# A two-layer MetaFormer block on one core: one weight load moved ahead of a prefill, narrower expert groups, a bias as one bf16 matmul, a row scale folded into the split

## The chip, the cores and the metric

The kernel runs on one core of a Trainium2 chip. The metric is the device time of one execution in microseconds, the median of several runs. The engines are called by their names: TensorE (PE in the profile; PEld is its weight load), VectorE (DVE), ScalarE (ACT), GpSimd (POOL) and SyncE (SP, which here only issues transfers). Each runs its own list of instructions in order and waits for the others by semaphores.

## The reference

The input is `x` of 4 x 512 x 16 x 16, that is T = 1024 tokens of C = 512 channels. There are two layers; each adds a mixing block and then a feed-forward block to the residual. What the change touches lies in layer 0:

```python
def _L0_conv_ref(x, w1, b1, w2, b2, w3, b3, alpha):   # x: layer norm over channels
    e1 = relu(einsum('dc,ncp->ndp', w1, xf) + b1[None, :, None])
    e2 = relu(einsum('dc,ncp->ndp', w2, xf) + b2[None, :, None])
    assembly = relu(einsum('oc,ncp->nop', w3, xf) + b3[None, :, None])
    attn = softmax(einsum('ndi,ndj->nij', e1, e2), axis=-1)
    return alpha[0] * einsum('ncj,nij->nci', xf, attn) + assembly

def _L0_ffn_ref(...):                                 # hidden_states: layer norm of the tokens
    x = rmsnorm(hidden_states, ln_weight)
    probs = softmax(x @ router_weight)                # 16 experts
    top_vals, top_idx = top_k(probs, 4)
    # every expert: silu(gate) * up, then down; the four best weighted by top_vals
    shared = (silu(x @ shared_gate_w) * (x @ shared_up_w)) @ shared_down_w
    return routed + shared
```

Each of the 1024 tokens goes to 4 of 16 experts, 4096 rows in all. An expert has gate and up weights of 512 x 2048 and down weights of 1024 x 512 in float32, 6 MB. Layer 1 (a channel gate, then quantized experts) is not touched by the change.

## The kernel before

**The head.** The tokens are normalised, transposed and embedded. Then a loop over eight tiles of 128 tokens runs on four engines at once. TensorE does for tile i, in this order: `scores(i + 1)`, `attention_T(i)` (transpose of the softmax, lines 1767 to 1774), `assemble(i)` (the w3 matmuls of line 1756 and the bias of line 1757, float32, a row of ones times `b3r`), and `attend(i)` (line 1782, which waits for ScalarE's copy of the transposed attention). From i = 5 on it also transposes rows for the router (`router_T`, line 1793) and makes their logits (line 1800). ScalarE does `soft(i + 1)` (the exponential, which waits for VectorE's row maximum, `s_nm`), `attT_out(i)` (line 744), then `shared_hi(i + 2)` for i up to 3: the shared expert's weights come in six pieces of 2048 columns through five slots of `stage`, and `shared_hi(c)` waits for piece c to land and writes its high float16 half. VectorE does `row_max(i + 1)` (line 1052), `add_assembly(i)`, `mix(i)` (line 1061), the statistics of the new row, `shared_lo(i)` (line 1040, the low half of piece i, which counts up `s_cv0`), after i = 3 and 5 a reciprocal square root (`ffn_scale`), and after i = 4, 5, 6 and 7 `two_rows`: for two tiles `ffn_rows` (subtract mean, times row scale `rs`, line 1071; times the norm weight, line 1073) and `rows_lo`. ScalarE's `rows_hi` (line 748) makes the high half of the same rows.

SyncE issues the loads in program order: x, w1, w2, w3, the shared pieces 0 to 4 (lines 451 and 455), six small parameters of layer 1 (lines 475 to 480), then, after `s_zr`, the prefill of `xs_rows` in device memory with a template row (line 482, counted by `s_zx`), then, after `s_cv0`, the shared piece 5 (line 455). `xs_rows` has room for every expert's group and for up to 32 overflow blocks. Then SyncE waits for `s_ord`, the order of the experts. ScalarE's queue issues six small loads at the start (line 700 on), counted by `s_par`.

**The windows.** Two windows of 256 tokens run the shared expert; in them VectorE also does the routing (`route_softmax` at line 1131 and on), in which experts are sorted by their number of tokens. GpSimd then scatters each token's row to `xs_rows`, to its expert's group (line 606). Sixteen windows follow, one for each expert in that order. The width of the window of rank r is fixed by `SIZES[r]`; a group with more tokens than that puts the rest in overflow blocks of 128, which a loop behind the last window runs one by one. In a window of n columns TensorE makes gate and up in four quarters, 192 matmuls of n columns (line 1860), and then the down product in blocks of 128 rows, 24 matmuls of 512 columns each (line 1870), or 24 that run in pairs for a last block of at most 64 rows (line 1880). During the window ScalarE and VectorE finish the quarters and turn the next expert's six pieces into float16 halves (lines 805 and 1270). SyncE loads the pieces of the expert after that through the same five slots, each after the slot's last conversion, and between pieces 4 and 5 the rows of its group (line 500). TensorE transposes those rows (`rows_T`, line 1850) after the second and the following quarters of the window before. GpSimd adds the results to `acc_rows` (line 615).

**The tail.** The sums are read back, and layer 1 follows.

Of the kernel before, what the change touches and what calls it, by code (L numbers as in the profile page):

```python
# [13 lines left out]
P = 128  # L14
# [4 lines left out]
def metaformer_kernel(nc, x, cw1, cb1, cw2, cb2, cw3, cb3, alpha, lnw, rw, gup, dwn, shg, shu, shd,  # L19
# [32 lines left out]
    SIZES = (320, 304, 304, 304, 288, 272, 272, 272, 256, 256, 256, 256, 240, 240, 240, 224)  # L52
# [19 lines left out]
    with ExitStack() as ctx:  # L72
# [3 lines left out]
        def sem(name):  # L76
            return ctx.enter_context(nc.semaphore(name))
# [39 lines left out]
        b3r = hT_f[0:1, 4 * C:5 * C]  # L117
# [186 lines left out]
        s_half = sem("s_half")  # L304
        s_over = sem("s_over")
# [134 lines left out]
        def _(sp):  # L440
# [36 lines left out]
            sp.dma_start(bn_s[:, 1, :], bnb.rearrange("(c p) -> p c", p=P), allow_slow_non_contiguous=True).then_inc(s_par1, 16)  # L477
            sp.dma_start(gnw_s[:, :], gnw.rearrange("(c p) -> p c", p=P), allow_slow_non_contiguous=True).then_inc(s_par1, 16)
# [5 lines left out]
            sp.wait_ge(s_cv0, 1)  # L484
            load_shared(5)
# [75 lines left out]
        def _(pool):  # L561
            step = [0]

            def link(ins):
                step[0] += 1
                ins.then_inc(s_cstep, 1)
                pool.wait_ge(s_cstep, step[0])
# [18 lines left out]
            pool.tensor_copy(zrow[:, 2 * C:XW].bitcast(F32)[:, E0:E0 + 1], slot[:, 0, 0:1]).then_inc(s_zr, 1)  # L586
            link(pool.memset(rtb[:, :], 0.0))
# [4 lines left out]
                           rtb[:, :].unsqueeze(1).to_broadcast([P, E1, C])).then_inc(s_zero, 16)  # L592

# [104 lines left out]
        def _(act):  # L698
# [47 lines left out]
            def rows_hi(i):  # L746
                act.wait_ge(s_xb, i + 1)
                act.copy(xbs[:, i, 0:C], xbf[i]).then_inc(s_xhi, 1)
# [241 lines left out]
        def _(dve):  # L990
# [74 lines left out]
            def ffn_rows(i):  # L1065

                if 2 <= i < LATE:
                    dve.wait_ge(s_xbp, i - 1)
                    dve.wait_ge(s_xhi, i - 1)
                    dve.wait_ge(s_xlo, i - 1)  # L1070
                link(dve.tensor_scalar(xbf[i], res[:, i, :], agg[:, i, 0:1], rs[:, 3, i:i + 1],
                                       ALU.subtract, ALU.mult))
                dve.tensor_tensor(xbf[i], xbf[i], lnw_b, ALU.mult).then_inc(s_xb, 1)

            def rows_lo(i):
                dve.wait_ge(s_xhi, i + 1)
                dve.tensor_tensor(xbs[:, i, C:2 * C], xbf[i], xbs[:, i, 0:C], ALU.subtract).then_inc(s_xlo, 1)
# [40 lines left out]
            def over_e(v):  # L1118
                return v.unsqueeze(2).to_broadcast([P, TT, E0])
# [11 lines left out]
            def route_softmax():  # L1131
                dve.wait_ge(s_lg, TT)
                dve.wait_ge(s_zero, 32)
                link(dve.tensor_reduce(rt8[:, 0, :], lg, AXX, ALU.max))
                dve.tensor_tensor(prob[:, :, :], lg, over_e(rt8[:, 0, :]), ALU.subtract).then_inc(s_sub, 1)
                dve.wait_ge(s_exp, 1)
                link(dve.tensor_reduce(rt8[:, 1, :], prob[:, :, :], AXX, ALU.add))
                link(dve.reciprocal(rt8[:, 2, :], rt8[:, 1, :]))
                link(dve.tensor_tensor(prob[:, :, :], prob[:, :, :], over_e(rt8[:, 2, :]), ALU.mult))
# [570 lines left out]
        def _(pe):  # L1710
# [41 lines left out]
            def assemble(i):  # L1752
                if i >= 2:
                    pe.wait_ge(s_asmd, i - 1)
                for c in range(CC):
                    pe.matmul(bank[4 + i % 2][:, :], xc[:, c, i * P:(i + 1) * P], w3T[c], start=(c == 0), stop=False)  # L1756
                pe.matmul(bank[4 + i % 2][:, :], ones[0:1, :], b3r, start=False, stop=True).then_inc(s_asm, 1)
# [368 lines left out]
```

## Time and profile before

| | |
|---|---|
| median of three runs | 1109.2 us (1108.84 to 1109.54) |
| the profiled execution | 1109.65 us |
| its span, first to last instruction | 1107.9 us |
| mean granted TensorE clock | 0.873 of full speed |
| TensorE busy | 896.8 us (81%) |
| VectorE busy | 670.8 us (61%) |
| ScalarE busy | 514.4 us (46%) |
| GpSimd busy | 201.1 us (18%) |
| HBM read and written | 145.88 MB and 48.20 MB |

Busy shares are means over stages with different limits. Times within the profile are microseconds from the first instruction; what an edit is worth is read in its own stage.

### The profile page before, as it was taken

What the parts mean: (1) busy time and instruction counts of PE and PEld (TensorE: products, weight loads), DVE (VectorE), ACT (ScalarE), POOL (GpSimd) and SP (SyncE); (2) the same over time, 40 slices, a digit from 0 to 9 for tenths busy, and PEclk for the clock granted to TensorE, in tenths of its full rate; (3) what the DMA queues carried; (4) which work ended last, traced back from release to release, by engine and by line L of the source; (5) the groups of instructions that cost most, each with busy time, mean ns of one, the idle gap of its engine ahead of it and who ended that gap; (6) DMA issues with size and microseconds to landing.
All of it is one profiled execution on the core that took longest, in us unless ns stands there. A gap on an engine that the chain in (4) does not pass through costs nothing.

```text
span 1107.9 us, 16231 instructions
## 1 busy us (share of the span) xinstructions
PE 896.8 (81%) x6131; PEld 614.4 (55%) x6135; DVE 670.8 (61%) x1286; ACT 514.4 (46%) x657; POOL 201.1 (18%) x199
## 2 busy tenths in 40 slices
PE   6863899999899999999999999999995223724653
PEld 4321477777556666766677677788783112701211
DVE  5352646835556566566656666556651886777973
ACT  4511241124546445455544555645442797425651
POOL 2000001066001110111111100011111000447554
PEclk8986889999999999999999999999998555656665
DMA  9994000544864765677567776677745354024128
GB/s 336 317 368 149 0 1 1 190 177 169 285 215 135 224 199 180 180 225 221 163 201 229 225 242 207 209 242 244 225 135 150 115 184 168 1 76 152 39 76 190
DMA packets 136786, 195.18 MB, mean 176 GB/s; under 512 B 10017, under 2 KB 85921, under 8 KB 136450
## 3 DMA queue, kind: packets, MB, share of 16 engines
q1 hardware_dynamic: 124544, 163.48, 44.6%
q0 software_dynamic: 11184, 30.33, 10.5%
q8 instruction: 51, 0.84, 0.3%
q10 hardware_dynamic: 978, 0.30, 0.1%
q14 instruction: 29, 0.24, 0.1%
HBM read 145.88 MB, written 48.20 MB: 175 GB/s over the span
## 4 chain that ended last, share of the span: by engine, by line
PE 57%; DVE 16%; DMA 8%; issue 6%; ACT 6%; POOL 3%; another core or an unknown queue 3%; SPq 1%; DVEq 0%; ACTq 0%; POOLq 0%
PE ps L1860 32%; PE ps L1870 15%; DMA xbs<-xs_rows 3%; DVE wbuf L1270 2%; ACT wbuf L805 2%; DMA area<-n_L_ffn_shared_up_w_dram 2%; PE ps L1880 2%; PE ps L1850 2%; PE ps L1782 2%; POOL xg_rows L670 1%; PE ps L1756 1%; DMA area<-og_rows,back 1%; DMA acc_rows<-xbs,slot 1%; POOL area L694 1%
## 5 line engine op out<-in xcount | busy, mean ns | idle before, releaser
L1860 PE MATMUL ps<-area,wbuf 128*128 128x256 f16 (+6 forms) x3840 | 449.3, 278 | 1.1 <-ACT area L795 1.1
L1860 PEld LDWEIGHTS ps<-area,wbuf 128*128 128x128 f16 x3840 | 375.0, 98 | 67.9 <-issue 3.4
L1270 DVE SCALAR_TENSOR_TENSOR wbuf<-area,wbuf 128x2048 f16<-128x2048 f32 x96 | 217.2, 2290 | 109.7 <-ACT wbuf L805 109.7
L1870 PE MATMUL ps<-wbuf,area 128*128 128x512 f16 (+2 forms) x960 | 211.2, 379 | 0.1
L805 ACT ACTIVATE wbuf<-area 128x2048 f16<-128x2048 f32 x96 | 179.9, 1905 | 0.0
L615 POOL DMA_INDIRECT acc_rows<-xbs,slot x40 | 65.5, 1638 | 513.2 <-DVE xbs L1303 348.2
L1870 PEld LDWEIGHTS ps<-wbuf,area 128*128 128x128 f16 (+2 forms) x960 | 96.0, 101 | 106.0 <-DVE area L1259 0.6
L1250 DVE SCALAR_TENSOR_TENSOR hbuf<-ps,sil 128x512 f32<-128x512 f32 (+6 forms) x112 | 61.5, 549 | 80.0 <-PE ps L1860 79.8
L776 ACT ACTIVATE sil<-ps 128x512 f32<-128x512 f32 (+6 forms) x112 | 53.8, 481 | 93.6 <-PE ps L1860 93.4
L783 ACT CAST area<-hbuf 128x512 f16<-128x512 f32 (+2 forms) x48 | 29.1, 607 | 124.5 <-DVE hbuf L1250 124.5
L786 ACT CAST area<-hbuf 128x304 f16<-128x304 f32 (+3 forms) x64 | 27.8, 435 | 99.6 <-DVE hbuf L1250 99.6
L1259 DVE TENSOR_TENSOR area<-hbuf,area 128x512 f16<-128x512 f32 (+2 forms) x48 | 34.4, 716 | 33.0 <-ACT area L783 33.0
L1263 DVE TENSOR_TENSOR area<-hbuf,area 128x304 f16<-128x304 f32 (+3 forms) x64 | 29.7, 463 | 32.1 <-ACT area L786 32.1
L795 ACT COPY area<-ps 128x1024 f16<-128x1024 f16 (+6 forms) x48 | 42.9, 894 | 9.0 <-PE ps L1850 8.9
L606 POOL DMA_INDIRECT xs_rows<-xbs,dest x32 | 36.4, 1137 | 58.1 <-DVE dest L1240 48.7
L1782 PE MATMUL ps<-wbuf 128*128 128x512 f32 x32 | 20.1, 760 | 30.7 <-ACT wbuf L744 30.7
L2050 PE MATMUL ps<-identb,area 128*128 128x128 bf16 x64 | 8.2, 270 | 36.3 <-DVE area L1639 36.3
L598 POOL TENSOR_TENSOR wbuf<-wbuf,tri 128x2048 f32<-128x2048 f32 x1 | 4.5, 4517 | 163.8 <-DVE wbuf L1146 163.8
L1850 PE MATMUL ps<-ident,xbs 128*128 128x128 f16 (+6 forms) x384 | 27.6, 214 | 7.5 <-DMA xbs<-xs_rows 6.3
L2061 PE MATMUL ps<-wbuf,area 128*128 128x512 bf16 x61 | 26.3, 574 | 7.1 <-ACT area L935 6.9
L2050 PEld LDWEIGHTS ps<-identb,area 128*128 128x128 bf16 x64 | 4.7, 116 | 48.9 <-DVE area L1639 48.9
L2002 PE MATMUL ps<-wbuf,ones 128*128 128x60 f32 x16 | 5.5, 445 | 30.7 <-DVE wbuf L1465 30.7
(346 smaller groups left out, 985.5 us busy)
## 6 DMA issues: line engine op xcount, KB each, us to landing
area<-_L_ffn_gate_up_proj_dram SPq DMA_DIRECT2D x128, 512.0 KB, 4.5
area<-in_L_ffn_down_proj_dram SPq DMA_DIRECT2D x32, 1024.0 KB, 7.2
xs_rows<-area SPq DMA_DIRECT2D x1, 17457.0 KB, 52.5
area<-in_L_ffn_Wg_dram SPq DMA_DIRECT2D x8, 1024.0 KB, 5.6
xbs<-xs_rows SPq DMA_DIRECT2D x28, 264.5 KB, 9.0
area<-in_L_ffn_Wd_dram SPq DMA_DIRECT2D x8, 512.0 KB, 6.6
acc_rows<-rtb POOLq DMA_DIRECT2D x1, 2304.0 KB, 15.3
wbuf<-in_x_dram SPq DMA_DIRECT2D x4, 512.0 KB, 5.9
```

Source lines behind the costliest of these rows:

```text
L606: pool.indirect_dma_start(xs_dram, bass.IndirectOffsetOnAxis(dest[:, k, i:i + 1], 0), xbs[:, i, :].bitcast(I32), None).then_inc(s_scat, 16)
L615: pool.indirect_dma_start(acc_dram, bass.IndirectOffsetOnAxis(slot[0:m, w % 3, b:b + 1], 0), osb[0:m, b, :], None, compute_op=ALU.add).the ...
L776: act.activation(sil[:, g % 2, 0:n], bank[2 * (g % 2)][:, 0:n], ACT.Silu, scale=1.0 / WSCALE)\
L795: act.copy(xT(w % 2, wide[w])[:, :, b0:b0 + m], src[:, :, 0:m]).then_inc(s_xTs, 1)
L805: act.activation(wbuf[:, (w - NSW + 1) % 2, 0, c * CH:(c + 1) * CH], stage[:, n % NSTG, :], ACT.Copy, scale=WSCALE).then_inc(s_hi, 1)
L1250: dve.scalar_tensor_tensor(out=hbuf[:, g % 2, 0:n], in0=bank[2 * (g % 2) + 1][:, 0:n], scalar=1.0 / WSCALE, in1=sil[:, g % 2, 0:n], op0=AL ...
L1259: dve.tensor_tensor(at[:, :, 1, :], hbuf[:, g % 2, 0:2 * n].rearrange("p (k n) -> p k n", k=2), at[:, :, 0, :], ALU.subtract).then_inc(s_h ...
L1270: dve.scalar_tensor_tensor(out=wbuf[:, at, 1, c * CH:(c + 1) * CH], in0=stage[:, n % NSTG, :], scalar=WSCALE, in1=wbuf[:, at, 0, c * CH:(c ...
L1782: last = pe.matmul(bank[6][:, :], attT[:, i % 2, j, :], xnT[:, n * TPI + j, :], start=(j == 0), stop=(j == TPI - 1))
L1850: last = pe.transpose(to[:, j * (P // 2):j * (P // 2) + m // 2].bitcast(F16), src, ident16[0:m, 0:m])
L1860: last = pe.matmul(to[:, j * n:(j + 1) * n], wbuf[:, par, wh, n0:n0 + P], xT(at, n)[:, xh * CC + k, :], start=first, stop=(k == CC - 1 and ...
L1870: last = pe.matmul(to[0:m, :], hT(n)[:, kk, hh, b0:b0 + m], wbuf[:, par, wh, n0:n0 + C], start=(kk == 0 and hh == 0 and wh == 0), stop=(kk ...
```

## The change

Four edits. SyncE issues piece 5 of the shared weights ahead of the last three small parameters and the prefill, still after `s_cv0`. The sixteen widths go from steps of 16 to steps of 8 (their sum from 4304 to 4184, the room for groups from 4352 to 4224 rows); the numbers of blocks and the windows over 256 stay. The assembly bias is split by GpSimd into three bf16 parts, which stand on partitions 0, 32 and 64 of a tile of zeros; one bf16 matmul with a matrix that picks these three rows adds them, and TensorE waits for `s_b3` before the first. The row scale `rs` is left out of `ffn_rows`, so that this is one operation; `rows_hi` and `rows_lo` put it in when they make the halves, and the logits, made from rows without it, are multiplied by it ahead of the softmax.

```diff
-    SIZES = (320, 304, 304, 304, 288, 272, 272, 272, 256, 256, 256, 256, 240, 240, 240, 224)
+    SIZES = (312, 304, 304, 296, 280, 272, 272, 264, 248, 240, 240, 240, 240, 232, 224, 216)
...
-        b3r = hT_f[0:1, 4 * C:5 * C]
+        b3r = xT_f[0:1, 1920:1920 + C]
+        b3b = hT_f[:, 4 * C:4 * C + C // 2].bitcast(BF16)
+        pick3 = hT_f[:, 4 * C + C // 2:4 * C + C // 2 + P // 2].bitcast(BF16)
+        b3m = hT_f[0:1, 4 * C + C // 2 + P // 2:5 * C].bitcast(BF16)
...
             sp.dma_start(bn_s[:, 1, :], bnb.rearrange("(c p) -> p c", p=P), allow_slow_non_contiguous=True).then_inc(s_par1, 16)
+            sp.wait_ge(s_cv0, 1)
+            load_shared(5)
             sp.dma_start(gnw_s[:, :], gnw.rearrange("(c p) -> p c", p=P), allow_slow_non_contiguous=True).then_inc(s_par1, 16)
...
             sp.wait_ge(s_zr, 1)
             sp.dma_start(xs_dram.rearrange("(t p) n -> p t n", p=P),
                          zrow.bitcast(I32).unsqueeze(1).to_broadcast([P, XROWS // P, XW // 2])).then_inc(s_zx, 16)
-            sp.wait_ge(s_cv0, 1)
-            load_shared(5)
...
+            link(pool.memset(b3b[:, :], 0.0))
+            link(pool.memset(pick3[:, :], 0.0))
+            for j in range(3):
+                link(pool.memset(pick3[32 * j:32 * j + 1, :], 1.0))
             link(pool.memset(rtb[:, :], 0.0))
...
+            pool.wait_ge(s_par, 16 * 6)
+            for h in range(0, C, C // 2):
+                piece = b3r[:, h:h + C // 2]
+                link(pool.tensor_copy(b3b[0:1, h:h + C // 2], piece))
+                link(pool.tensor_tensor(piece, piece, b3b[0:1, h:h + C // 2], ALU.subtract))
+                link(pool.tensor_copy(b3m[:, 0:C // 2], piece))
+                link(pool.tensor_copy(b3b[32:33, h:h + C // 2], b3m[:, 0:C // 2]))
+                link(pool.tensor_tensor(piece, piece, b3m[:, 0:C // 2], ALU.subtract))
+                ins = pool.tensor_copy(b3b[64:65, h:h + C // 2], piece)
+                if h == 0:
+                    link(ins)
+            ins.then_inc(s_b3, 1)
...
-                act.copy(xbs[:, i, 0:C], xbf[i]).then_inc(s_xhi, 1)
+                act.activation(xbs[:, i, 0:C], xbf[i], ACT.Copy, scale=rs[:, 3, i:i + 1]).then_inc(s_xhi, 1)
...
-                link(dve.tensor_scalar(xbf[i], res[:, i, :], agg[:, i, 0:1], rs[:, 3, i:i + 1],
-                                       ALU.subtract, ALU.mult))
-                dve.tensor_tensor(xbf[i], xbf[i], lnw_b, ALU.mult).then_inc(s_xb, 1)
+                dve.scalar_tensor_tensor(out=xbf[i], in0=res[:, i, :], scalar=agg[:, i, 0:1], in1=lnw_b,
+                                         op0=ALU.subtract, op1=ALU.mult).then_inc(s_xb, 1)
...
-                dve.tensor_tensor(xbs[:, i, C:2 * C], xbf[i], xbs[:, i, 0:C], ALU.subtract).then_inc(s_xlo, 1)
+                dve.scalar_tensor_tensor(out=xbs[:, i, C:2 * C], in0=xbf[i], scalar=rs[:, 3, i:i + 1],
+                                         in1=xbs[:, i, 0:C], op0=ALU.mult, op1=ALU.subtract).then_inc(s_xlo, 1)
...
-                link(dve.tensor_reduce(rt8[:, 0, :], lg, AXX, ALU.max))
-                dve.tensor_tensor(prob[:, :, :], lg, over_e(rt8[:, 0, :]), ALU.subtract).then_inc(s_sub, 1)
+                link(dve.tensor_tensor(prob[:, :, :], lg, over_e(rs[:, 3, :]), ALU.mult))
+                link(dve.tensor_reduce(rt8[:, 0, :], prob[:, :, :], AXX, ALU.max))
+                dve.tensor_tensor(prob[:, :, :], prob[:, :, :], over_e(rt8[:, 0, :]), ALU.subtract).then_inc(s_sub, 1)
...
-                pe.matmul(bank[4 + i % 2][:, :], ones[0:1, :], b3r, start=False, stop=True).then_inc(s_asm, 1)
+                if i == 0:
+                    pe.wait_ge(s_b3, 1)
+                pe.matmul(bank[4 + i % 2][:, :], pick3[:, :], b3b[:, :], start=False, stop=True).then_inc(s_asm, 1)
```

On GpSimd `link` makes the next instruction wait for this one.

## Rows read from the trace of the kernel before

**Rows 1.** Busy time by stretch: us from the start, length, engines, clock, DMA

```profile
66.60:96.50 29.90, 7.59 (x19) 2.87 (x18) 7.97 (x23) 0.03 (x1) 0.00 (x0) 0.64 0.98 341
...
280.00:836.00 556.00, 549.74 (x4288) 396.71 (x4286) 338.01 (x405) 284.14 (x329) 62.53 (x38) 1.00 0.68 209
```

**Rows 2.** Waits in 28 to 145 us: us in total, times, longest

```profile
ACT wbuf L718 <- DMA area<-L_ffn_shared_down_w_dram: 29.9, 1, 29.9
```

**Rows 3.** SyncE's queue in order of time: start, us in the queue, line

```profile
37.82 1.36 SPq L478 DMA_DIRECT2D gnw_s<-n_L_ffn_gate_norm_w_dram  x1
...
41.58 0.51 SPq L482 DMA_DIRECT2D xs_rows<-area  x1
42.13 40.49 SPq L455 DMA_DIRECT2D area<-L_ffn_shared_down_w_dram  x1
```

**Rows 4.** Line 455, two issues, from issue to landing

```profile
DMA to landing us min/median/max: 10.8/32.6/54.4
```

**Rows 5.** Chain of waits, 28 to 160 us: start, us, what

```profile
43.55 1.05 PE ps L1757 x2
...
59.40 1.93 PE ps L1782 x4
...
66.63 29.90 another core or an unknown queue
...
99.23 3.62 PE ps L1782 x4
...
111.96 3.02 PE ps L1782 x4
...
145.02 7.99 PE ps L1860 x48
```

**Rows 6.** VectorE in order of time: start, us, line, operation [idle before]

```profile
30.80 2.29 DVE L1040 SCALAR_TENSOR_TENSOR wbuf<-area,wbuf 128x2048 f16<-128x2048 f32 x1 [9.74 <-ACT wbuf L718]
...
75.13 0.42 DVE L1052 TENSOR_REDUCE nmx<-ps 128x1 f32<-128x256 f32 x1
...
106.88 0.54 DVE L1071 TENSOR_SCALAR hbuf<-res,agg,rs 128x512 f32<-128x512 f32 x1
107.46 0.69 DVE L1073 TENSOR_TENSOR hbuf<-hbuf,wbuf 128x512 f32<-128x512 f32 x1
...
110.63 0.41 DVE L1052 TENSOR_REDUCE nmx<-ps 128x1 f32<-128x256 f32 x1
...
161.42 0.69 DVE L1250 SCALAR_TENSOR_TENSOR hbuf<-ps,sil 128x512 f32<-128x512 f32 x1 [3.46 <-PE ps L1860]
...
174.11 2.49 DVE L1259 TENSOR_TENSOR area<-hbuf,area 128x512 f16<-128x512 f32 x1 [0.68 <-ACT area L783]
```

**Rows 7.** ScalarE in order of time

```profile
30.61 2.80 ACT L725 ACTIVATE wbuf<-ps,b1c 64x512 f32<-64x512 f32 x4
...
58.88 0.36 ACT L744 COPY wbuf<-ps 128x256 f32<-128x256 f32 x1
```

**Rows 8.** GpSimd by line and shape: busy us, mean ns of one

```profile
L657 POOL TENSOR_TENSOR wbuf<-wbuf,xbs 128x256 f32<-128x256 f32 x8 | 6.5, 808 | 16.5 <-DVE wbuf L1647 16.5
...
L598 POOL TENSOR_TENSOR wbuf<-wbuf,tri 128x2048 f32<-128x2048 f32 x1 | 4.5, 4517 | 163.8 <-DVE wbuf L1146 163.8
```

**Rows 9.** TensorE by line and shape, 280 to 840 us

```profile
L1860 PE MATMUL ps<-area,wbuf 128*128 128x304 f16 x576 | 75.9, 293 | 0.0
...
L1860 PE MATMUL ps<-area,wbuf 128*128 128x240 f16 x576 | 60.5, 266 | 0.0
```

**Rows 10.** All engines in order of time, two windows of 240 columns

```profile
721.69 10.00 PE L1860 MATMUL ps<-area,wbuf 128*128 128x240 f16 x96
...
747.65 6.70 DVE L1270 SCALAR_TENSOR_TENSOR wbuf<-area,wbuf 128x2048 f16<-128x2048 f32 x3 [1.15 <-ACT wbuf L805]
...
764.58 0.62 PE L1850 MATMUL ps<-ident,xbs 128*128 128x128 f16 x8 [0.89 <-DMA xbs<-xs_rows]
...
785.63 10.00 PE L1860 MATMUL ps<-area,wbuf 128*128 128x240 f16 x96
```

More of the change, by code:

```diff
@@ L304, in metaformer_kernel @@
         s_half = sem("s_half")
+        s_b3 = sem("s_b3")
         s_over = sem("s_over")
```

## The prediction

> **What bounds the kernel now.** Read first the busy time by stretch, for where no engine works. Between 66.6 and 96.5 us ScalarE is busy for 0.03 us and TensorE for a quarter of the time, while the DMA engines are full; between 280 and 836 us, the sixteen expert windows, TensorE is busy for 549.7 of 556 us [rows 1]. So the head holds a hole, and the windows hold none of note. Then the list of waits names the hole: ScalarE waited 29.9 us, once, for a transfer of the shared expert's down weights [rows 2]. Third, SyncE's own queue says why that transfer was late: the prefill of xs_rows is issued at 41.58, and the sixth piece (line 455) stands behind it at 42.13 [rows 3]. The same line's two issues took 10.8 and 54.4 us to land [rows 4]: the 54.4 is this one (42.13 + 54.4 = 96.5), the 10.8 the fifth piece, with no prefill ahead. Last, the chain of waits shows that the hole is on the path: 29.90 us under an unnamed queue from 66.63, then attend(4) at 99.23 [rows 5].
>
> **The sixth piece moved.** On SyncE's queue it goes past gnw_s, the two wcat loads, the wait for s_zr and the prefill, so it is issued where gnw_s is now, 37.8 [rows 3]. It has a wait ahead of it, s_cv0 ≥ 1, for the conversion of the first piece; that ends at 30.80 + 2.29 = 33.1 [rows 6]. Queued behind the wait are the three small loads, whose values are read only in layer 1, and the prefill. Landing: 37.8 + 10.8 = 48.6 by the near row, 92.2 by the far one; I take the near one, since nothing large stands ahead. ScalarE asks for it at 66.6, so 18 us of cover remain. The prefill starts one issue later (about 2 us) and is 65 blocks of 128 rows in place of (4352 + 4096)/128 = 66. Today the piece behind it is in at 96.5, so it will be in by about 98. ScalarE waits for it (s_zx) only inside window 0, which starts near 116 (below). Cost nothing, cover 18 us.
>
> What is late next? ScalarE does not go on at 66.6: soft(5) needs row_max(5), which ends at 75.13 + 0.42 = 75.55 on VectorE [rows 6]. Elsewhere the end of a row maximum is followed by the next attend 0.92 us later (110.63 + 0.41 to 111.96, [rows 5, 6]). So attend(4) would start at 76.47 in place of 99.23: **22.8 us**, not 29.9. It also ran slow, 3.62 us against 1.93 for the same four matmuls at 59.40 [rows 5], after a stretch whose mean granted clock is 0.64 [rows 1], that is the lower of the two levels once the work ahead of the hole is taken off; without the hole **1.7 us** more. The next two, 3.02 and one like it, follow waits of about 3 us that stay; I give them nothing (bound: 1.1 us each gained).
>
> **Bias in one bf16 pass.** Eight times two fp32 matmuls, 1.05 us together [rows 5], become one bf16 matmul of 512 columns: at the 0.418 ns per column below, 0.21 us; 0.83 us less each, 6.7 in all, but only where TensorE's own order sets the pace. That holds for i = 0 and 1: 1.66. At i = 2 the bias ends at 59.40 and ScalarE's transposed attention at 58.88 + 0.36 = 59.24 [rows 5, 7]: only 0.16 is left before the loop of VectorE (mix, statistics, piece conversion, row maximum) binds. So **1.8 us** up to i = 3, and **0.8** at i = 7, where the embedding transposes follow the bias directly; nothing at i = 4 to 6, where TensorE waits for ScalarE after the bias anyway (far bound 6.7 in all).
>
> Its preparation: GpSimd gets five memsets ahead of its zero stores (about 1.4 us, nobody waits early for those) and twelve operations on one partition by 256. The nearest row is 128x256 at 0.81 us [rows 8]: at most 12 x 0.81 = 9.7 us. They wait for six loads that ScalarE itself has seen landed when it starts line 725 at 30.61 [rows 7]. So s_b3 is up by 40.3 at the latest, with the joins between them perhaps 42; TensorE asks for it at 43.55 [rows 5]. Behind that wait stand the rest of TensorE's head and all that follows. Nothing, far bound 2 us.
>
> **Row scale folded.** The pair 0.54 + 0.69 (lines 1071, 1073) becomes one operation with two tensors, 0.69 [rows 6]. In the block from 106.88 to 110.63, 3.75 us, four of these become two, and rows_lo keeps its length but now waits for ScalarE's cast of the same row: 2 x 0.61 issue, 2 x 0.69, and about 0.05 of hand-over give 2.65. **1.1 us** for each of the two blocks on the path (i = 4 and 5), **2.2**; the third lies beside TensorE, the fourth beside window 0. The extra multiply of the logits, 0.3 us, stands ahead of 161.42, where VectorE waits 3.46 us for the next gate matmuls [rows 6]; without that cover it costs 0.3.
>
> Head: 22.8 + 1.7 + 1.8 + 0.8 + 2.2 = 29.3; window 0 starts at 145.02 - 29.3 = 115.7 [rows 5].
>
> **Widths.** The sum falls from 4304 to 4184, 120 columns; each meets 192 gate and up matmuls. Price: (75.9/576 - 60.5/576)/(304 - 240) = 0.418 ns [rows 9], so 9.6 us if TensorE alone bounds. 32 columns lie in the eight windows over 256, which have cover (TensorE waits for no rows there after the first): 2.57, less half of the first window's 0.64, which only lengthens its wait for rows: **2.25**. The other 88 lie in windows of two blocks, 7.06. There TensorE waits 0.89 us for rows of xs at 764.58 [rows 10]. The loop: a window starts at 721.69; the last conversion ends at 747.65 + 6.70 = 754.35, 32.66 later; SyncE then loads the rows of the window after next, which TensorE takes at 764.58, 10.2 later; the second half of the gate and the down phase follow, to 785.63, 21.05. Together 63.9 us for two windows, 31.97 each, against 31.1 for TensorE without the wait. So at 240 columns it is this loop that binds, and conversion and transfer in it don't depend on the width. A column enters half of its gate once in two windows, beside a like amount ahead of the conversions: worth half. I take half of 7.06, plus the last window's other half (8 columns, no load behind it): **3.9**, bounds 0 and 7.06.
>
> **Sum**: 29.3 + 2.25 + 3.9 = 35.4. The profiled execution took 1109.65 us (span 1107.9 and 1.75 around it), 0.45 above the median of 1109.2; 1109.65 - 35.4 = 1074.2, and by the median 1073.8. I say 1074.
>
> **Rivals.** *GpSimd in VectorE's way.* While GpSimd ran 4.52 us on 128x2048 (line 598, [rows 8]), a subtraction of VectorE took 2.49 in place of 0.69 [rows 6]: 0.40 us lost per us of GpSimd. If the twelve bias operations fall on VectorE's normalisation before 21 us, that is 9.7 x 0.40 = 3.9 us, if the embeddings behind it have no slack: 1078. The Trainium skill ("SBUF — State Buffer", Who interferes with whom) makes it an exclusive lock held for the whole instruction, for VectorE operations with two inputs in SBUF or in a two-port mode; the trace agrees in kind at that one place. By the lock in full it is 9.7 us: 1084. Against it: statistics have one input, and twelve one-partition operations are short. Chance 0.10.
>
> *The piece stays late.* If it shares the engines with the prefill behind it, it lands by the far row at 92.2: 4.3 of the hole goes, the bias at i = 0 to 3 is swallowed, 3.0 and 6.15 remain: 1109.65 - 13.5 = 1096. Against it: 6 us between its issue and the prefill's. 0.04.
>
> *Windows bound by TensorE after all, or the clock staying up*: 3.2 and 2.2 more, 1069. Against: the 0.9 us waits, already there. 0.05.
>
> *An overflow block, the slower side.* If any rank has more tokens than its width, a block runs alone behind the last window. Price: 6.29 MB of weights at 341 GB/s [rows 1], 18.4; six conversions, twice 6.70, 13.4; one block's gate and down, half of 31, 16: 48 us, 1122. It decides from one token too many. The reference's router on its own inputs gives, sorted, 306, 298, 297, 292, 277, 266, 263, 260, 242, 236, 233, 233, 232, 229, 217, 215; the new widths are 1 to 9 above. 0.03.
>
> **How the numbers follow.** The case as summed has 0.77 (0.01 is left for a gain that goes elsewhere entirely), its own range 1070 to 1078 (half of each far bound: widths 1.6 down and 2 up, clocks 1.1 and bias 1). With the rivals beside it 1068 to 1082 leaves out the late piece, the overflow and a little of the others. A change of 0.2% (2.2 us) is about the least that a measurement of this kernel tells from none: faster 0.96 (all cases but the last two), same 0.01, slower 0.03 (the overflow).
>
> **What would show it.** ScalarE's wait before its sixth piece is gone and soft(5) waits for VectorE's row maximum; attend(4) takes 1.9 us; two fp32 biases are one matmul of 0.2; window 0 starts at 115 to 117; the two-block windows follow each other in 31 to 32 us, with TensorE still waiting for xs rows, longer than 0.9; the tail behind the last window is unchanged. I am wrong if a wait on s_b3 appears, if VectorE's first statistics stretch, or if the two-block windows run at TensorE's pace.

## The result and the profile after

The changed kernel takes 1073.97 us (median of 4 runs, 1071.56 to 1076.32) where the kernel before takes 1109.02 (4 runs, 1107.0 to 1109.54): ratio 0.9687, 95% interval 0.9661 to 0.9713. The forecast was 1074.0. The four runs spread over 4.8 us, so agreement to a tenth is luck. By the spans of the two profiles the gain is 34.8 us, 35.4 forecast: 29.0 up to window 0, 1.1 in it, 1.15 lost in the first expert window, 1.65 and 3.57 gained in the next seven windows of three blocks and the first seven of two, 0.64 in the last. Several terms of the sum were off, and their errors cancelled; the experiments separate most of them.

The profiled execution took 1074.81 us, span 1073.1. The stretch of the hole first (columns as in [rows 1]):

```profile
66.60:96.50 29.90, 22.66 (x79) 11.05 (x77) 22.75 (x48) 6.75 (x13) 0.00 (x0) 1.00 0.84 299
```

TensorE (22.66 of 29.9 us), VectorE (22.75) and ScalarE (6.75) work again, at a granted clock of 1.00 where it was 0.64. The largest wait from 28 to 125 us, against [rows 2]:

```profile
ACT wbuf L758 <- DVE nmx L1073: 30.1, 6, 7.7
```

soft(i) now waits for VectorE's row maximum, six times, and for no transfer. SyncE's queue, against [rows 3], and the landing of the two issues of line 459 (455 before), against [rows 4]:

```profile
37.58 1.37 SPq L459 DMA_DIRECT2D area<-L_ffn_shared_down_w_dram  x1
38.99 1.75 SPq L484 DMA_DIRECT2D gnw_s<-n_L_ffn_gate_norm_w_dram  x1
...
41.89 0.51 SPq L488 DMA_DIRECT2D xs_rows<-area  x1
```

```profile
DMA to landing us min/median/max: 6.8/8.6/10.4
```

The piece is issued at 37.58 without waiting and lands in 6.8 us, at 44.4, 21.5 us before ScalarE takes it at 65.94. (Should the 10.4 be its own and the 6.8 that of the fifth piece, the cover would still be 18 us.) The chain of waits, against [rows 5] (start, us, what; lines 1757, 1782, 1860 are 1781, 1806, 1884 now):

```profile
45.07 0.21 PE ps L1781
...
58.74 2.00 PE ps L1806 x4
...
75.84 2.00 PE ps L1806 x4
...
86.08 2.00 PE ps L1806 x4
...
98.66 3.54 PE ps L1806 x4
...
115.98 6.81 PE ps L1884 x48
```

The bias takes 0.21 us where it took 1.05, attend(4) starts at 75.84 (99.23 before) and takes 2.00, and window 0 starts at 115.98: 29.0 us earlier, 29.3 forecast. One block of two rows on VectorE, against [rows 6]:

```profile
81.87 1.41 DVE L1092 SCALAR_TENSOR_TENSOR hbuf<-res,agg,wbuf 128x512 f32<-128x512 f32 x2
83.41 1.42 DVE L1097 SCALAR_TENSOR_TENSOR xbs<-hbuf,rs,xbs 128x512 f16<-128x512 f32 x2
84.74 0.42 DVE L1073 TENSOR_REDUCE nmx<-ps 128x1 f32<-128x256 f32 x1
```

From 81.87 to 84.74 it takes 2.87 us (2.65 forecast, 3.75 before). The expert windows, the first one and the first of 240 columns, against [rows 10]:

```profile
250.60 12.88 PE L1884 MATMUL ps<-area,wbuf 128*128 128x312 f16 x96
267.72 1.03 PE L1874 MATMUL ps<-ident,xbs 128*128 128x128 f16 x8 [4.24 <-DMA xbs<-xs_rows]
268.55 8.46 PE L1884 MATMUL ps<-area,wbuf 128*128 128x312 f16 x48
...
592.66 10.00 PE L1884 MATMUL ps<-area,wbuf 128*128 128x240 f16 x96
604.12 0.62 PE L1874 MATMUL ps<-ident,xbs 128*128 128x128 f16 x8 [1.46 <-DMA xbs<-xs_rows]
```

In the first window TensorE waits 4.24 us for rows of xs and runs the next 48 matmuls in 8.46; the later 48 of the same width take 6.52. In the windows of two blocks the waits for rows are 1.46, 0.82, 1.08, 1.31 and 0.97. The tail is as it was: the last window's down phase starts 34.8 us earlier, and the span ends 34.8 us earlier.

### The profile page after: what moved, and what is told of

The parts are those of the page before. It is cut to its first block, busy times and chain, and to the rows that moved or that the text cites. A ratio compares the mean times of both kernels' runs of the same rounds, so it can differ in the third digit from the quotient of the medians.

```text
span 1073.1 us, 16229 instructions
## 1 busy us (share of the span) xinstructions
PE 877.6 (82%) x6127; PEld 612.4 (57%) x6127; DVE 667.7 (62%) x1279; ACT 512.5 (48%) x657; POOL 207.8 (19%) x216
## 4 chain that ended last, share of the span: by engine, by line
PE 53%; DVE 18%; DMA 10%; ACT 8%; issue 7%; POOL 3%; SPq 1%; DVEq 0%; ACTq 0%; POOLq 0%
PE ps L1884 29%; PE ps L1894 14%; DMA xbs<-xs_rows 4%; ACT wbuf L826 3%; DVE wbuf L1292 3%; DMA area<-n_L_ffn_shared_up_w_dram 2%; PE ps L1904 2%; PE ps L1874 2%; PE ps L1806 2%; POOL xg_rows L691 1%; DMA area<-og_rows,back 1%; DMA acc_rows<-xbs,slot 1%; DVE hbuf L1272 1%; PE ps L1778 1%; POOL area L715 1%
## 5 line engine op out<-in xcount | busy, mean ns | idle before, releaser
L1884 PE MATMUL ps<-area,wbuf 128*128 128x256 f16 (+11 forms) x3840 | 439.2, 276 | 1.1 <-ACT area L816 1.1
L1894 PE MATMUL ps<-wbuf,area 128*128 128x512 f16 (+5 forms) x960 | 211.7, 380 | 0.2
L1894 PEld LDWEIGHTS ps<-wbuf,area 128*128 128x128 f16 (+5 forms) x960 | 98.6, 104 | 104.0 <-DVE area L1281 1.7
L1272 DVE SCALAR_TENSOR_TENSOR hbuf<-ps,sil 128x512 f32<-128x512 f32 (+11 forms) x112 | 60.6, 541 | 76.0 <-PE ps L1884 75.9
L797 ACT ACTIVATE sil<-ps 128x512 f32<-128x512 f32 (+11 forms) x112 | 53.0, 473 | 91.3 <-PE ps L1884 91.3
L804 ACT CAST area<-hbuf 128x512 f16<-128x512 f32 (+5 forms) x48 | 28.6, 595 | 123.2 <-DVE hbuf L1272 123.2
L1281 DVE TENSOR_TENSOR area<-hbuf,area 128x512 f16<-128x512 f32 (+5 forms) x48 | 33.7, 703 | 32.4 <-ACT area L804 32.4
L1285 DVE TENSOR_TENSOR area<-hbuf,area 128x304 f16<-128x304 f32 (+5 forms) x64 | 29.4, 459 | 31.8 <-ACT area L807 31.8
L816 ACT COPY area<-ps 128x1024 f16<-128x1024 f16 (+11 forms) x48 | 42.1, 876 | 10.4 <-PE ps L1874 10.2
L1778 PE MATMUL ps<-area,wbuf 128*128 128x512 f32 x64 | 31.1, 632 | 0.0
```

The lines of the kernel that those rows point to most:

```text
L797: act.activation(sil[:, g % 2, 0:n], bank[2 * (g % 2)][:, 0:n], ACT.Silu, scale=1.0 / WSCALE)\
L816: act.copy(xT(w % 2, wide[w])[:, :, b0:b0 + m], src[:, :, 0:m]).then_inc(s_xTs, 1)
L1272: dve.scalar_tensor_tensor(out=hbuf[:, g % 2, 0:n], in0=bank[2 * (g % 2) + 1][:, 0:n], scalar=1.0 / WSCALE, in1=sil[:, g % 2, 0:n], op0=AL ...
L1281: dve.tensor_tensor(at[:, :, 1, :], hbuf[:, g % 2, 0:2 * n].rearrange("p (k n) -> p k n", k=2), at[:, :, 0, :], ALU.subtract).then_inc(s_h ...
L1884: last = pe.matmul(to[:, j * n:(j + 1) * n], wbuf[:, par, wh, n0:n0 + P], xT(at, n)[:, xh * CC + k, :], start=first, stop=(k == CC - 1 and ...
L1894: last = pe.matmul(to[0:m, :], hT(n)[:, kk, hh, b0:b0 + m], wbuf[:, par, wh, n0:n0 + C], start=(kk == 0 and hh == 0 and wh == 0), stop=(kk ...
```

## The experiments

Times are medians; kernels of one group shared a chip and the runs of the kernel before (1108.4 us in all three groups, 1109.0 beside the changed kernel). The one changed version that was run in two groups, the bias undone, differs by 3.1 us between them, so small terms are read from the starts of stages. For the head, by the timeline of TensorE:

| kernel | attend(4), us | attend(6), us | window 0 starts |
|---|---|---|---|
| before | 3.61 | 3.65 | 145.02 |
| after | 1.98 | 3.54 | 115.98 |
| only the move | 3.78 | 3.59 | 122.05 |
| move undone | 3.78 | 3.68 | 139.82 |
| bias undone, twice | 3.66, 3.65 | 3.78, 3.78 | 125.85, 125.52 |
| fp32 bias, 128 rows | 3.15 | 3.23 | 118.18 |
| bf16 bias four times | 3.19 | 3.31 | 117.52 |
| scale undone | 1.98 | 3.67 | 119.19 |
| split twice | 1.98 | 3.45 | 116.17 |

**Move undone.** The sixth piece stands behind the prefill again; the rest of the change stays.

```
-            sp.wait_ge(s_cv0, 1)
-            load_shared(5)
             sp.dma_start(gnw_s ...
...
             sp.dma_start(xs_dram ...).then_inc(s_zx, 16)
+            sp.wait_ge(s_cv0, 1)
+            load_shared(5)
```

> The changed kernel with the sixth piece back behind the prefill (the other three edits stay). Theory, by the terms of the prediction: ScalarE's hole returns, about 30 us at 66, and with it goes what the bias gained before it. 22.8 (hole) + 1.7 (slow attend(4)) + 1.8 (bias at i = 0 to 3, swallowed by the wait) = 26.3 above the changed kernel's 1074.0: 1100.3; up to 1102.5 if attend(5) and the first half of window 0 are slow again too (1.0 and 1.2 in the two traces). Window 0 then starts at 142 to 144. Rival, the parts add up independently: 24.5, 1098.5. Rival, the piece was late for another reason than its place in the queue: no wait returns, 1074.

Measured: 1100.32 us, ratio to before 0.9927 (0.9899 to 0.9955). The place in the queue is the cause of the hole; TensorE waits for ScalarE again:

```profile
97.73 3.78 PE L1806 MATMUL ps<-wbuf 128*128 128x512 f32 x4 [24.73 <-ACT wbuf L765]
```

The median is the theory's 1100.3, but the trace is not the theory's: window 0 starts at 139.82, 23.8 us later than after, where the theory had 26.3 and 142 to 144. The piece lands at 95.1, 1.4 us earlier than in the kernel before, and attend(5) stays at the full level (1.98 us for 3.01). The rival's 24.5 is as near, and the runs, from 1094.33 to 1104.1, don't tell the two apart.

**Only the move**, on the kernel before.

```
+            sp.wait_ge(s_cv0, 1)
+            load_shared(5)
             sp.dma_start(gnw_s ...
...
-            sp.wait_ge(s_cv0, 1)
-            load_shared(5)
```

> The kernel before with the sixth piece moved and nothing else. Theory of the prediction: 22.8 (hole) + 1.7 (attend(4) at full clock) = 24.5 faster, 1084 by the 1108.4 that before took beside the last runs. Theory two, from the kernel with the bias undone, where attend(4) was slow (3.66 us) though there was no hole and the stretch from attend(6) to assemble(7) was slow too: the move gives the 22.8 alone, 1085.6, and the clock takes back up to 5, 1091. The reading is attend(4)'s time and the start of window 0: 120 to 121 by the first, 122 to 128 by the second. Rival, the piece lands late beside the prefill: 1096 and a wait of ScalarE for it.

Measured: 1086.13 us, ratio 0.9798 (0.9774 to 0.9821), 22.2 us less than before. Window 0 starts 22.97 us earlier. attend(4) itself starts 22.1 earlier (77.11 for 99.23), 0.7 short of the forecast's 22.8 for the hole. It is as slow as it was, with 2.28 us of idle time ahead of it and not 25, and the assembly behind it is slow as well (granted clock 0.57 from 77.11 to 87.89). The rest comes from attend(5), which now runs at the full level: 1.98 us for 3.01.

```profile
77.11 3.78 PE L1782 MATMUL ps<-wbuf 128*128 128x512 f32 x4 [2.28 <-ACT wbuf L744]
80.83 1.22 PE L1764 MATMUL ps<-wbuf 64*128 64x256 f32 x2
81.98 0.69 PE L1773 MATMUL ps<-ident,wbuf 128*128 128x128 f32 x2
82.46 5.50 PE L1756 MATMUL ps<-area,wbuf 128*128 128x512 f32 x8
```

**Bias undone**: fp32 bias of one row again, GpSimd's split and memsets out. Run twice, on two chips.

```
-                if i == 0:
-                    pe.wait_ge(s_b3, 1)
-                pe.matmul(bank[4 + i % 2][:, :], pick3[:, :], b3b[:, :], ...
+                pe.matmul(bank[4 + i % 2][:, :], ones[0:1, :], b3r, ...
```

> The changed kernel with the bias as fp32 matmuls again and without GpSimd's work for it. Theory by the terms: 1.8 + 0.8 = 2.6 slower, 1076.6, window 0 at 118.6. By the two traces, in which the first assembly took 5.70 us after and 4.52 before, the gain up to i = 3 is 0.7 in place of 1.8: 1075.5, window 0 at 117.5. Rival, GpSimd's twelve operations cost VectorE time on the path (eight normalisations took 4.97 us after, 3.74 before): taking them away gives 1.2 back, 1074 or less, and window 0 starts at 116 or earlier.

> The kernel with the bias undone once more, on another chip. Theory, the 10.6 us are the bias edit's: 10 to 11 slower than the changed kernel's 1074.0 again, with a slow stretch from attend(6) to assemble(7). Rival, the place where the clock falls in the head differs from execution to execution: attend(4) slow again, but the later stretch at full clock, window 0 at 119 to 121 and 1077 to 1080.

Measured: 1084.55 us, 0.9783 (0.9756 to 0.981); the second time 1081.42, 0.9742 (0.9719 to 0.9765). Both theories of the first expectation fell: 7.5 to 10.6 us, not 1.5 to 2.6. Window 0 starts 9.9 and 9.5 us later than after. The second profile, TensorE:

```profile
77.95 3.65 PE L1788 MATMUL ps<-wbuf 128*128 128x512 f32 x4 [2.27 <-ACT wbuf L749]
...
102.43 3.78 PE L1788 MATMUL ps<-wbuf 128*128 128x512 f32 x4 [2.36 <-ACT wbuf L749]
106.01 1.06 PE L1799 MATMUL ps<-ident,hbuf 128*128 128x128 f32 x4
106.86 3.43 PE L1806 MATMUL ps<-rw_s,sil 128*128 128x16 f32 x16
110.13 0.67 PE L1779 MATMUL ps<-ident,wbuf 128*128 128x128 f32 x2
110.59 6.03 PE L1762 MATMUL ps<-area,wbuf 128*128 128x512 f32 x8
```

attend(4) runs at the lower of the two levels, 1.2 GHz, again (3.65 for 1.98), and so does all from attend(6) to assemble(7) (granted clock 0.54 from 102.43 to 116.5): 6.03 us for 3.60, 3.43 for 1.90, 1.06 for 0.60. In the first profile, against after, attend(1) to attend(4) start 2.3 to 2.4 us later, the slow attend(4) adds 1.7, and the stretch from attend(6) to window 0 adds 5.8, of which the bias of i = 7 itself is 0.8. So some 3 us are longer matmuls and 6.6 the clock. Both profiles, on two chips, have it at the same places, which speaks for the kernel and against chance.

**When the clock falls: one row, fp32 or filled time.** First the bias in fp32 over 128 rows, zeros in 127 of them:

```
+            link(pool.memset(b3f[:, :], 0.0))
+            pool.tensor_copy(b3f[0:1, :], b3r[:, :]).then_inc(s_b3, 1)
...
+                pe.matmul(bank[4 + i % 2][:, :], ones[:, :], b3f[:, :], ...
```

> The changed kernel with the bias in fp32 again, but as a product over 128 rows (the bias in the first, zeros in the rest) in place of one row: the same columns and the same passes, so 1.05 us each as with one row. Theory, the 10.6 us that undoing the bias cost are 2.9 of longer matmuls and the rest TensorE's clock, which falls with the work on one row: here the clock stays as in the changed kernel, 1076 to 1077, and attend(4) takes 1.98. Rival, the clock falls for the longer time itself or by chance: 1084, and attend(4) takes 3.7. Rival, GpSimd's twelve operations are what mattered: without them 1074 or less.

Then the bf16 product four times, with a quarter of the weight:

```
-                link(pool.memset(pick3[32 * j:32 * j + 1, :], 1.0))
+                link(pool.memset(pick3[32 * j:32 * j + 1, :], 0.25))
...
+                for t in range(4):
+                    last = pe.matmul(bank[4 + i % 2][:, :], pick3[:, :], b3b[:, :], start=False, stop=(t == 3))
```

> The changed kernel with the bf16 bias product done four times with a quarter of the weight, 0.85 us in place of 0.21, so that TensorE is filled nearly as long as with the fp32 bias. In the three profiles with an fp32 bias and no hole attend(4) was slow (3.15 to 3.78 us), in all with the bf16 bias it took 1.98. Theory, the filled time makes the clock fall: attend(4) above 3 us, window 0 at 118 or later, 1077 to 1082. Rival, the fp32 passes make it fall: attend(4) 1.98, and only the 0.6 us longer products at i = 0, 1 and 7 count: window 0 at 117.5 to 118, 1075 to 1076.

Measured: 1079.28, 0.9742 (0.9718 to 0.9767), and 1079.1, 0.9735 (0.971 to 0.976). The first lies between its forecasts, 1076 to 1077 and 1084. Its product is also shorter than was assumed: 0.86 us from its start to the next one's, where the one-row product takes 1.05:

```profile
50.91 1.02 PE L1766 MATMUL ps<-area,ones 128*128 128x512 f32 x2
51.77 1.88 PE L1791 MATMUL ps<-wbuf 128*128 128x512 f32 x4
```

attend(4) in the second, with the bias ahead of it:

```profile
71.91 1.03 PE L1782 MATMUL ps<-area 128*128 128x512 bf16 x4
75.40 3.19 PE L1808 MATMUL ps<-wbuf 128*128 128x512 f32 x4 [2.46 <-ACT wbuf L765]
```

attend(3), attend(4) and attend(6) in the changed kernel:

```profile
66.10 1.98 PE L1806 MATMUL ps<-wbuf 128*128 128x512 f32 x4 [0.73 <-ACT wbuf L765]
...
75.84 1.98 PE L1806 MATMUL ps<-wbuf 128*128 128x512 f32 x4 [3.11 <-ACT wbuf L765]
...
98.66 3.54 PE L1806 MATMUL ps<-wbuf 128*128 128x512 f32 x4 [3.34 <-ACT wbuf L765]
```

For attend(4), neither fp32 nor the one row is what it takes: bf16 over 128 rows does it too. Common to the five slow cases without the hole is a TensorE that worked from 39 to 73 us with hardly a pause. With the short bias it paused 0.73 us in each of two turns, waited 3.11 us ahead of attend(4), longer than the 2.3 to 2.5 of the slow cases, and stayed at the full level. That the pauses are the cause is not shown: the wait changes together with them, and attend(6) is slow in every profile, behind waits of 2.4 to 3.5 us, also where attend(4) and attend(5) ran at the full level. The slow stretch that runs on from attend(6) to assemble(7) came only with the bias undone, both times; not with these two, and not with only the move, which has the same one-row bias. Why stays open.

In the last kernel only 1.5 of the 5 us stand in the head (window 0 at 117.52, where its theory had 118 or later). Its first assembly ran at the full level, 3.60 us for 5.90 after, and attend(0) starts 1.1 us earlier, so 2.6 were lost behind that. 3.1 more fall on its windows of two blocks, where waits for rows of 1.49 and 2.24 us recur.

**Row scale undone.**

```
-                act.activation(xbs[:, i, 0:C], xbf[i], ACT.Copy, scale=rs[:, 3, i:i + 1])
+                act.copy(xbs[:, i, 0:C], xbf[i])
...
+                link(dve.tensor_scalar(xbf[i], res[:, i, :], agg[:, i, 0:1], rs[:, 3, i:i + 1], ...
+                dve.tensor_tensor(xbf[i], xbf[i], lnw_b, ALU.mult)
```

> The changed kernel with the row scale applied in its own pass again. Theory by the terms: 1.1 for each of two blocks of two rows, 2.2 slower, 1076.2; by the changed kernel's trace the blocks took 2.87 us and not 2.65, so 0.88 each, 1075.7. Each block takes 3.75 us again. Rival, the blocks are hidden beside TensorE's work: 1074.0, and window 0 starts at 116.0 as in the changed kernel.

Measured: 1076.82, 0.9713 (0.9688 to 0.9739); window 0 3.2 us later than after. Two blocks of 0.88 make 1.76; attend(5) is slow as well, 2.92 for 2.00:

```profile
87.31 2.92 PE L1805 MATMUL ps<-wbuf 128*128 128x512 f32 x4 [3.10 <-ACT wbuf L765]
```

The blocks are on the path. Of the rest, 0.9 is again the clock (0.66 granted from 87.31 to 90.2); 0.4 is that the loop started later. The time alone does not show it: its interval overlaps that of after.

**GpSimd's split with twelve more operations ahead of it.**

```
             pool.wait_ge(s_par, 16 * 6)
+            for _ in range(12):
+                link(pool.tensor_copy(b3m[:, 0:C // 2], b3r[:, 0:C // 2]))
```

> The changed kernel with twelve more operations of GpSimd, one partition by 256, ahead of the twelve that split the bias, so that GpSimd works beside VectorE for about twice the 7.15 us (16.50 to 23.65). Theory, what VectorE loses (eight normalisations 4.97 us in place of 3.74) lies behind the landing of the first shared piece, and the bias is asked for only at 45: nothing, 1074, window 0 at 116 to 116.5. Rival, VectorE's loss is on the path: 1.2 to 2.4 more, 1075 to 1077, window 0 at 117 to 118.5. The Trainium skill (SBUF — State Buffer, Who interferes with whom) describes a lock held for the whole instruction; by it in full the loss would be the 7 us themselves, 1081.

Measured: 1077.08, 0.9721 (0.9696 to 0.9747), an interval that overlaps that of after. Window 0 starts at 116.17 and the first expert window at 250.62 (250.60 after), so the head lost nothing that lasts. The span of the profiled execution is 1073.9, 0.8 above after's; the 3 us of the median are not traced to the split. VectorE's eight normalisations with GpSimd beside them:

```profile
18.33 4.97 DVE L1058 TENSOR_SCALAR wbuf<-res,agg,rs 128x512 f32<-128x512 f32 x8
```

4.97 us here and after, 3.74 without GpSimd's work (bias undone): 1.23 lost, in cover. In the changed kernel two small operations ahead of them lose 0.46 more (0.28 and 0.52 us for 0.17 each). The Trainium skill ("SBUF — State Buffer", Who interferes with whom) says that the two engines share a port pair, and that against a VectorE instruction in a two-port mode whoever issues first holds it for the whole instruction while the other blocks. The trace agrees in kind; but GpSimd was busy for over 4 of these 5 us, so that in full it would have cost about that much, and 1.23 is what was lost. In which mode the normalisations ran, no row shows.

**The widths, and the rows of xs.** Old widths in the changed kernel:

```
-    SIZES = (312, 304, 304, 296, 280, 272, 272, 264, 248, 240, 240, 240, 240, 232, 224, 216)
+    SIZES = (320, 304, 304, 304, 288, 272, 272, 272, 256, 256, 256, 256, 240, 240, 240, 224)
```

> The changed kernel with the old widths. Theory, the loop over the rows of xs binds in the windows of two blocks: 2.25 + 3.9 = 6.15 slower, 1080.1; the windows of 240 columns with 0.9 us waits for rows, those of 256 with none. Rival, TensorE alone bounds: 9.6 slower, 1083.6. Rival, the loop binds wholly and width costs nothing there: 2.3 slower, 1076.3.

Then, with either set of widths, the rows of xs issued earlier (SyncE's two waits ahead of them move with them):

```
-                    if c == 5:
+                    if c == (5 if r == 0 else 0 if r == 1 else 3):
                         for b, (b0, m) in enumerate(blocks[w]):
```

> The changed kernel with the rows of xs issued ahead of the weight pieces they now follow: for the second expert window ahead of its first piece, for all later ones ahead of its fourth. Theory, the loop through those rows binds the windows of two blocks and the first window: the waits there (1.46, 0.82, 1.08, 1.31, 0.97 = 5.6 us, and 4.24 in the first window) go, and with the last one the slow half behind it (8.46 against 6.52, and 0.4 of transposes, 2.4): 12.2 faster, 1061.8. Rival, the weight pieces behind the rows are late in their place: the waits move to the conversions, 1068 to 1074. Rival, the waits are not on the path: 1074.

> The same with the old widths. Theory, without the loop over the rows TensorE alone bounds and a column costs its whole price: 120 columns x 192 matmuls x 0.418 ns = 9.6 us more than with the new widths, and the time from the first expert window to the last is 9.0 longer (8 of the columns lie behind that). Rival, something other than the rows made the width cheap in the two-block windows: about 2.5 to 4.5 more, as between the changed kernel and its version with the old widths.

Measured: 1076.25, 0.9723 (0.9703 to 0.9743); 1063.73, 0.9602 (0.9578 to 0.9627); 1071.5, 0.9678 (0.965 to 0.9707). Where it lies, in us, from the starts of the windows on TensorE:

| kernel | first expert window | other seven of three blocks | first seven of two |
|---|---|---|---|
| before | 45.48 | 265.43 | 225.41 |
| old widths | 43.55 | 265.43 | 225.61 |
| after | 46.63 | 263.78 | 221.84 |
| rows early, old widths | 40.54 | 265.43 | 222.73 |
| rows early | 39.90 | 263.79 | 218.47 |

Old against new with the rows late: the seven windows of three blocks give 1.65, the windows of two 3.6, the last one 0.64 more, and the first takes back 1 to 3: together 3 to 5 by the trace, 2.3 by the medians (4.0 by the ratios to before), 6.15 forecast. With the old widths the first window's wait is shorter, and the 48 matmuls behind it run at the full level (columns as before):

```profile
265.95 0.62 PE L1874 MATMUL ps<-ident,xbs 128*128 128x128 f16 x8 [2.83 <-DMA xbs<-xs_rows]
266.41 6.68 PE L1884 MATMUL ps<-area,wbuf 128*128 128x320 f16 x48
```

That the shorter wait keeps the clock up is not so: with only the move, a wait of 2.77 us was followed by slow matmuls.

```profile
273.68 0.76 PE L1850 MATMUL ps<-ident,xbs 128*128 128x128 f16 x8 [2.77 <-DMA xbs<-xs_rows]
274.23 8.26 PE L1860 MATMUL ps<-area,wbuf 128*128 128x320 f16 x48
```

With the rows early that wait is gone, and so are those in the later windows:

```profile
250.24 12.88 PE L1884 MATMUL ps<-area,wbuf 128*128 128x312 f16 x96
262.96 0.61 PE L1874 MATMUL ps<-ident,xbs 128*128 128x128 f16 x8
263.40 6.52 PE L1884 MATMUL ps<-area,wbuf 128*128 128x312 f16 x48
```

The first window is 6.7 us shorter than after (forecast 6.6) and those of two blocks 3.4 (forecast 5.6). There another wait stands close behind, for VectorE's remainder of h, late behind the split of the weights:

```profile
765.91 6.65 PE L1894 MATMUL ps<-wbuf,area 128*128 128x512 f16 x30 [0.89 <-DVE area L1281]
```

It is 0.28 at 240 columns, 0.57 at 232 and 0.89 at 224: the narrower the window, the less of it is hidden. So the widths were worth 7.2 us by the trace with the rows early (0.64 + 1.64 + 4.26 + 0.64) and 7.8 by the medians, 9.6 expected: without the waits for rows TensorE still doesn't bound alone. With the new widths and the rows early the kernel is the fastest: 0.9602 of before, 10.2 us below the changed kernel by the medians, 9.4 by the ratios to before.

**Overflow**: the last width one step too narrow for its group of 215 tokens.

```
-    SIZES = (..., 232, 224, 216)
+    SIZES = (..., 232, 224, 208)
```

> The changed kernel with the last width 208 in place of 216, so that the smallest group, 215 tokens, has seven too many and one block runs alone behind the last window. By the prediction's price: 48 us more, less 0.6 for the narrower window, 1121. Rival, parts of it overlap with the last window's end: 25 to 35 more, 1100 to 1108. Rival, its transfers and conversions follow one another with waits between them that the sum doesn't have: 60 or more, over 1134.

Measured: 1142.74 us, 1.0314 (1.0284 to 1.0344), 68.8 above the changed kernel.

```profile
819.01 1.03 PE L1980 MATMUL ps<-ident,xbs 128*128 128x128 f16 x8 [8.53 <-DMA xbs<-xs_rows]
849.98 12.30 PE L1884 MATMUL ps<-area,wbuf 128*128 128x128 f16 x192 [29.93 <-ACT area L886]
862.11 5.34 PE L1894 MATMUL ps<-wbuf,area 128*128 128x512 f16 x24
```

By the two spans it is 66.3. From the end of the last window's down phase (799.97 + 10.52) to 867.45 are 57 us, and the narrower window gives 0.6 back. The sum of 48 lacked the row load with its 8.5 us of wait; loads, conversions and matmuls stand one behind the other, as in the third forecast. Another 10 lie in the tail, whose first weights are now issued at 844.04 in place of 784.14; that this is why the tail is longer was not tried.

## Why the prediction was right, and where it wasn't

- **The hole, 22.8.** Right in its mechanism and 0.7 too much: alone it moves attend(4) by 22.1, and window 0 by 22.97 with what attend(5) gains at the full level. The step that mattered was to ask what ScalarE waits for next, VectorE's row maximum, and not to count the 29.9 us of the wait.
- **attend(4) at full clock, 1.7, put down to the move.** This step failed. The slow attend(4) was laid to the hole ahead of it; without the hole it is 3.78 us all the same. The full level came with the short bias, in seven profiles; whether by the pauses that this gives TensorE in the turns before stays open. It takes both edits: with the short bias and the hole back (move undone) it is 3.78 as well. So the 1.7 us were gained, but not by the move alone, as the sum had it.
- **The bias, 1.8 + 0.8.** Mis-sized: its own matmuls are worth about the 2.6 (some 3 measured), but undone it costs 9.5 to 9.9 in the head, since the clock goes with it. That edits in one head add up was the assumption behind it, and it failed: undoing each part costs window 0 23.8, 9.9 and 3.2 us, 36.9 together, and all of them gained 29.0. With only the move, window 0 starts at 122.05; with the scale folded and the widths new as well, but the old bias, at 125.85, later.
- **Row scale, 2.2.** 1.76 in the two blocks (2.87 us each and not 2.65: the scaled cast takes 0.72, and VectorE waits for it), about 1 in the clock.
- **The cover of the split and the wait on s_b3.** Right, and on the safe side: the split ran from 16.50 to 23.65 and not up to 42, and the wait never showed. The rival's 3.9 us of VectorE were 1.7, and hidden, though VectorE's first stretch did grow, which the prediction had named as a sign of being wrong: ScalarE's line 746 starts at 30.96 (30.61 before), released by the first shared piece, which landed at 29.1.
- **The first assembly.** Not foreseen: 5.70 us in the chain, 4.52 before, a greater part of it at the lower level (granted clock 0.60 and 0.75); so the bias at i = 0 came 1.5 us later than before, and attend(4) 1.2 later than the 74.6 that the terms make. attend(5) at full level (2.00 for 3.02) and the first half of window 0 (6.81 for 7.99) gave 1.0 and 1.2 back, which had been given nothing.
- **Widths in the windows over 256, 2.25.** Mis-sized. The seven later windows gave 1.65, where the column price makes 1.93 of their 24 columns: 0.64 for each of two, 0.35 for the last. The first lost more than it saved. The forecast had it wait longer by what its narrower half saved, 0.3; the wait grew by 1.15 (3.09 to 4.24), and the slow matmuls behind it, which the kernel before has too (8.01 us for 6.68), cost 0.6 more.
- **Widths in the windows of two blocks, 3.9.** Right within 0.3 (3.6 + 0.64), and in part for the reason given: the waits for rows grew past 0.9, from 3.2 us in all to 5.6, and took most of what the narrower windows did not give. But with the rows early the same step gave 4.3 + 0.64 and not the whole 7.06, as VectorE's wait stands close behind. The loop over the rows is not the only thing that makes a column cheap there, and the factor of one half was fortunate.
- **The overflow's price, 48**, measured 66 by the spans and 69 by the medians: it lacked a load in series and what comes late behind the block.

## What to carry to other kernels

Price a removed wait by the next thing that the waiting engine, and then the path, needs, not by its length. Price a width by the loop that binds in its stage: here a load queued behind weights that aren't needed as soon was worth more (10 us) than the width itself. And small edits on TensorE ahead of a short wait needn't add up: the same edit was worth 3 us by its matmuls and 9.5 to 9.9 with the clock.

## What the runs showed of the hardware

- In the loop of the head TensorE's clock was at the lower level in attend(4) after a filled stretch with a shorter idle time at its end (2.3 to 2.5 us, five profiles: 3.15 to 3.78 us for 1.98) and at the full level after one with pauses and a longer idle time (3.11 us, seven profiles). In attend(6) it was at the lower level for most of the four matmuls in all fourteen profiles (3.23 to 3.78 us). The length of the last idle time alone doesn't tell it.
- The same in the first expert window: a wait for rows of 4.24 us was followed by matmuls at the lower level in part (8.46 us for 6.52 at 312 columns), and so was one of 3.09 in the kernel before (8.01 for 6.68 at 320) and one of 2.77 with only the move (8.26 for 6.68); one of 2.83 with the old widths was not.
- An fp32 product of 512 columns took 1.05 us from one row and 0.86 from 128 rows; four bf16 products of 512 columns over 128 rows took 0.86 together. The single row saved nothing.
- A GpSimd subtraction on one partition by 256 took 0.66 to 0.72 us, near the 0.81 of an operation with two inputs on 128 partitions by 256 [rows 8]; casts and copies on one partition took 0.39 to 0.48.
